# A drain of GpSimd moved ahead of the scatters, and a third closing batch added by VectorE

### What does this kernel compute?

```
x = x + gnn(layernorm(x), adj, nodemask, ...)          # 5 layers: h@W, A^T@m, GRU cell
z = layernorm(x)
vals, idx = top_k(z @ gate_w + gate_b, 2)              # 2 of 16 experts
h = relu(z @ w1[e] + b1[e])
expert_out = h @ w2[e] + b2[e]
moe = sum(softmax(vals) * expert_out[idx])
y = z + moe
out = x + (y - mean(y)) / sqrt(var(y) + 1e-5) * gamma + beta
```

### Which lines change?

`DIRECT` goes from 2 to 3: the third closing batch (number 2, counted from 0) is added by VectorE in SBUF and no longer by TensorE in PSUM. GpSimd's `drain` is issued ahead of the loop of scatters, and no longer between the wait for the last scatters and the closing stage; that wait stays.

```
-    DIRECT = 2
+    DIRECT = 3
...
+            pool.drain()
             pairs(pool, send_results)
             for u in range(SLOTS):
                 pool.wait_ge(res_sent[u], PAIRS // SLOTS * 2 * 16)
-            pool.drain()
```

### What did one profiled run look like?

How to read it: one execution, slowest core, us unless ns; L and a number is a source line. 1 busy time by engine, 2 the same in 40 slices (tenths; PEclk the granted TensorE clock), 3 DMA queues, 4 the chain that set the end, 5 groups by cost and what they waited for, 6 DMA issues and landing times.

```text
span 846.9 us, 15748 instructions
## 1 busy us (share of the span) xinstructions
PE 791.4 (93%) x4542; PEld 654.9 (77%) x4542; DVE 729.4 (86%) x2311; ACT 520.2 (61%) x1028; POOL 484.3 (57%) x496
## 2 busy tenths in 40 slices
PE   6999999999999999999999999999999899999291
PEld 4777787787887788788788788788988789999130
DVE  5889989999989998998998998988897578887398
ACT  4776776685686686677668577565544344455064
POOL 3565528536634833842753563364777777777464
PEclk9999999999999999999999999999999899999697
DMA  9325101300300210220130000031323443331483
GB/s 314 133 75 175 50 1 39 112 1 27 124 1 17 83 53 7 75 70 1 36 116 1 26 27 0 14 96 55 96 80 90 129 115 101 89 101 57 157 300 139
DMA packets 55810, 67.40 MB, mean 80 GB/s; under 512 B 9259, under 2 KB 36625, under 8 KB 55600
## 3 DMA queue, kind: packets, MB, share of 16 engines
q1 hardware_dynamic: 46160, 48.70, 18.4%
q0 software_dynamic: 8704, 16.93, 5.6%
q10 hardware_dynamic: 864, 0.76, 0.3%
HBM read 44.12 MB, written 23.28 MB: 80 GB/s over the span
## 4 chain that ended last, share of the span: by engine, by line
PE 76%; DVE 9%; POOL 5%; issue 3%; DMA 3%; SPq 2%; ACT 1%; POOLq 0%; ACTq 0%; DVEq 0%
PE bank L586 11%; PE bank L588 10%; PE bank L587 10%; PE bank L601 8%; PE bank L604 8%; PE bank L621 4%; PE bank L809 3%; PE bank L678 2%; PE bank L663 2%; PE bank L679 2%; PE bank L773 2%; POOL result L562 2%; PE bank L642 2%; DVE stat L1308 1%; PE bank L758 1%
## 5 line engine op out<-in xcount | busy, mean ns | idle before, releaser
L465 POOL TENSOR_TENSOR halves<-h,halves 128x512 fp32r<-128x512 f32 x80 | 103.7, 1296 | 193.7 <-ACT halves L836 192.8
L480 POOL DMA_INDIRECT dispatched<-payload,slots x128 | 131.0, 1024 | 34.2 <-issue 33.0
L899 ACT ACTIVATE r_sb<-bank,bias_rz 128x512 f32<-128x512 f32 x80 | 54.8, 686 | 110.3 <-PE bank L588 110.3
L957 ACT ACTIVATE adj_raw<-bank 128x512 f32<-128x512 f32 x72 | 43.0, 597 | 100.3 <-PE bank L760 100.3
L586 PE MATMUL bank<-halves,w_hh_hi 128*128 128x512 f32 x240 | 95.4, 397 | 2.6 <-DVE w_fused_lo L1219 1.3
L836 ACT ACTIVATE halves<-bank 128x256 fp32r<-128x256 f32 (+1 forms) x188 | 93.1, 515 | 7.7 <-PE bank L737 7.0
L588 PE MATMUL bank<-halves,w_hh_hi 128*128 128x512 f32 x240 | 95.0, 396 | 0.0
L587 PE MATMUL bank<-halves,w_hh_lo 128*128 128x512 f32 x240 | 94.8, 395 | 0.0
L458 POOL TENSOR_TENSOR norm<-norm,exponent 128x4 f32<-128x4 f32 x48 | 63.1, 1314 | 47.7 <-DVE norm L1006 24.5
L601 PE MATMUL bank<-edges_all,halves 128*128 128x512 f32 x320 | 90.0, 403 | 0.0
L915 ACT ACTIVATE n_sb<-t_sb,cols 128x256 f32<-128x256 f32 x160 | 72.6, 501 | 24.1 <-DVE t_sb L1196 23.6
(11 more groups left out here) (215 smaller groups left out, 2278.1 us busy)
## 6 DMA issues: line engine op xcount, KB each, us to landing
adj_raw<-in_adj SPq DMA_DIRECT2D x16, 1024.0 KB, 5.2
adj_raw<-dispatched SPq DMA_DIRECT2D x120, 65.0 KB, 1.9
payload<-in_L_ffn_w SPq DMA_DIRECT2D x8, 512.0 KB, 4.0
edges_all<-result SPq DMA_DIRECT2D x16, 256.0 KB, 3.5
x<-in_x SPq DMA_DIRECT2D x1, 3072.0 KB, 13.1
dispatched<-payload,slots POOLq DMA_INDIRECT x128, 2.4
adj_raw<-result SPq DMA_DIRECT2D x8, 256.0 KB, 5.0
payload<-result SPq DMA_DIRECT2D x8, 256.0 KB, 5.1
```

Source lines behind the costliest of these rows:

```text
L465: pool.tensor_tensor(h_lo[s], h[s][:, :], h_hi[s].bitcast(FP32), ALU.subtract).then_inc(h_lo_ready, 1)
L480: pool.indirect_dma_start(out=dispatched[:, :], out_offset=bass.IndirectOffsetOnAxis(ap=slots[s][:, n:n + 1], axis=0), in_=payload[s][:, n ...
```

### How fast was the old version?

| what | value |
|---|---|
| time, median of 3 runs | 850.77 us (849.45 to 851.13) |
| the profiled execution | 848.69 us, span 846.9 us |
| busy over the span: TensorE, VectorE, ScalarE, GpSimd | 93%, 86%, 61%, 57% |
| VectorE busy from 805 to 830 us | 24.62 of 25.00 us |
| TensorE's granted clock, 795 to 805 us and 805 to 830 us | 0.50 and 0.99 of full speed |

### What was predicted before the run?

The closing stage was taken to wait for loaded results, then for TensorE at half clock: batch 3 lands near 802.4, plus 3.8 us gives 806.2 against 807.03, a gain of 0.8 us from 850.77 to 849.9 us, range 848.6 to 851.2.

### What happened to the run time?

Change in run time: +0.3%.

The changed kernel is slower: 853.13 us (median of 20 runs, 850.34 to 855.21) against 850.23 us for the kernel before in the same comparison (median of 20 runs, 849.28 to 853.01); the ratio is 1.003, with a 95% interval of 1.002 to 1.004. The profiled execution took 853.04 us with a span of 851.3 us, a span 4.4 us longer than that of the profile before.

The account below looks back on a forecast made before the run.

Parts of the forecast that it names:

- with the drain gone: Closing stage, GpSimd: without the drain there, batch 0 should be ready some 3 us earlier.
- The strongest way to end slower: Ahead of the first scatter: drain outlasts the gap by 2 to 3 us, delaying scatters; about 852.5 us; slower by over 0.2%: 0.10.
- The gap ahead of the scatters: Ahead of the first scatter: gap of 11.18 us, about as long as the 10.23 us idle; no cost expected from the drain.
- The gain of the third direct batch: Closing stage: VectorE adds batch 2 in 2.83 us of idle time; TensorE's batch 3 sum at 806.2, gain 0.8 us.
- The drain as what holds up batch 0: Closing stage: GpSimd takes batch 0 at 802.65, after the drain, though its statistics are ready near 799.2.

### Why was the prediction wrong?

The prediction was a gain of 0.8 us, to 849.9 us; the change cost 2.9 us (853.13 against 850.23).

**The main cause.** In all six kernels a drain of GpSimd that came after indirect DMAs, with no other drain between, took 8.87 to 9.40 us, wherever it stood. The kernel before paid it in the closing stage, 8.89 us from 793.7, while the loads of results came in, and the drain at the program's end was then short: 0.55 us. With the drain moved ahead of the scatters, the 9 us after the scatters fell to the program's own closing drain. It started beside GpSimd's last operation, at 841.7, took 9.38 us, and ended 3.7 us after SyncE was done at 847.4. That is exposed time: 841.7 + 9.4 - 847.4 = 3.7. Less the 0.6 us gained in the closing stage this makes +3.1 us, and 2.9 was measured. With the third direct batch and the drain left behind the scatters the kernel took 849.57 us; with a drain in both places 849.52; with no explicit drain 853.01; with the drain moved and no third direct batch 853.24. In these kernels the loss of some 3 us follows one thing, whether a drain stands behind the scatters and ahead of the end.

**The step that failed: "with the drain gone".** The prediction took the drain for a cost that lies where it is written and goes away with it. It expected batch 0 to be ready some 3 us earlier and the drain to cost nothing ahead of the scatters, and had no term for the end of the program; there the runs showed 3.7 us. The trace of the kernel before held both numbers, 8.89 us for the explicit drain and 0.55 us for GpSimd's closing one, in the views of their two lines; the prediction only inferred the first from 10.23 us of idle time and did not look behind the last store. The strongest way to end slower that it named, a drain that outlasts the gap ahead of the scatters by 2 to 3 us, did not happen. That its time for this case, 852.5 us, lies near the measured 853.13 is chance: the loss came from another place.

**The gap ahead of the scatters: right in the outcome.** The prediction expected a drain in this gap of 11.18 us to cost nothing. It starts 1.8 us into the gap, takes 9.22 us, from 570.7 to 579.9, and the first scatter starts at 580.70, where it had started at 580.03 before. Counted from VectorE's last work on that scatter's tile, the first scatter comes 0.4 to 0.7 us later in the three kernels with a drain there than in the three without, so the drain does outlast the gap a little. But the second scatter follows 1.30 us behind the first with it and 3.07 us behind without it (580.70 and 582.00, before 580.03 and 583.10), which makes up for it; why, no run shows. With drains in both places the kernel was not slower than the kernel before (ratio 0.9988, 0.9978 to 0.9999), so the front drain costs nothing that can be measured.

**The gain of the third direct batch: the mechanism right, the size nearly so.** VectorE was to add batch 2 in idle time, for a gain of 0.8 us, bounded by TensorE, which then adds batch 3 first at half its clock. From the first load of results to the last store's issue the profiles show 50.83 us before and 50.21 after, 0.6 us less. The other profiles agree in direction: 50.24 with the third direct batch alone, and 51.50 with the drain moved and no third direct batch (with TensorE's granted clock at 0.96 from 805 to 830 us, where it was 0.99 before). TensorE started batch 3 at 803.93 and was done for VectorE at 807.75, 3.8 us later, as predicted, at a granted clock of 0.50, its level of 1.2 GHz. In timed runs the gain alone is not resolved (849.57 against 850.25, ratio 0.9993, interval 0.9982 to 1.0005).

**The drain as what holds up batch 0: true, and worth nothing.** GpSimd took batch 0 at 802.65 before, when its drain ended (793.7 + 8.9 = 802.6). With the drain gone from the closing stage GpSimd took batch 0 at 800.71, without delay. But VectorE then waited 1.85 us for TensorE, and with the third direct batch and the drain left in its old place it waited 1.85 us for batch 0; from the first load to the statistics of batch 3 it was 12.78 and 12.82 us.

**What the profiled spans add.** They differ by 4.4 us, more than the medians: 3.7 are the closing drain, -0.6 the closing stage, and 1.3 come from a later last scatter, 792.79 against 791.46. That part does not come from the moved drain: it was also there, 792.99, with the third direct batch and no drain ahead of the scatters, and in six profiles it went with a granted clock of TensorE of 0.94 instead of 1.00 between 669 and 700 us. It hardly enters the medians: the profiled execution of the kernel before, at the clock of 1.00, was 1.5 us faster than that kernel's median, and the one without an explicit drain, also at 1.00, 1.8 us faster than its own (851.20 against 853.01), while the four at 0.94 lay within 0.4 us of theirs. So the two profiled spans most likely compare a quick execution of the kernel before with a usual one of the changed kernel.

### What carries over to other kernels?

The drain's 9 us were not removed by moving or leaving out the drain: they fell to the next one, and the last one stands at the end of the program, where only the other engines' last work covers it (5.7 of 9.4 us here). Ahead of such a move, read the drains of each engine at the program's closing line, and ask what made them short. An explicit drain of GpSimd placed behind its last indirect DMA, where loads are awaited anyway, hid about 9 us here, of which 3.7 come back when it is left out.

### What did the runs show of the hardware?

The drain's length went neither by the number of indirect DMAs ahead of it nor by how long ago they were: 9.22 us at 570.7 after 112 of them, 8.89 us after all 272 in the kernel before, and 9.38 us at 841.7 although the last of them had been issued 49 us earlier and had landed before the closing stage began. With tensor operations alone since the last drain it was 0.54 to 0.55 us. So the closing drain did not wait for its transfers to land; what the 9 us are spent on the runs do not show.

The short closing drains end with their engine's last instruction: in the kernel before ScalarE's at 843.0, where its last normalisation ends at 842.99, and GpSimd's at 841.5, 0.1 us after its last multiplication (841.00 + 0.44). In the changed kernel that multiplication ends at 842.16 (841.72 + 0.44), and the drain lasts 8.9 us beyond it, as long as the explicit drains behind the scatters (8.87 and 8.89).

The page "VectorE: DVE Perf Modes" of the Trainium skill, in its section "The DRAIN you can't avoid", says that the drains which the runtime puts around a program take a constant of about 12 ns on all five engines. No line of these profiles shows those drains, and they are not to be taken for the program's own: at its closing line SyncE's took 7 ns, ScalarE's 1,532 ns and GpSimd's 546 or 9,377 ns. The page "Runtime: NRT & Kernel Launch" of the Trainium skill, in "The ~15µs preamble/postamble breakdown", says that the closing barrier waits for all engines to be done. That barrier is the runtime's, behind the program; the program's own, at line 60, did likewise here: SyncE waited 3.8 us in it for GpSimd.
